# Ids and upper parts two tables ahead, layer 2 in halves, late steps between the steps of products

## The chip, the cores and the metric

The kernel runs on one core of one Trainium2 chip. The metric is the device time of one execution in microseconds (us). The engines are called as the profile calls them: PE is TensorE (PEld its weight loads), DVE is VectorE, ACT is ScalarE, POOL is GpSimd, SP is SyncE.

## The reference

A DLRM tower for 512 samples, in fp32:

```python
e = stack([tbl_f[ids[:, f]] for f in range(26)], axis=1)   # 512 x 26 rows of 128
T = concat([r_dense[:, None, :], e], axis=1)               # 27 items a sample
Z = einsum('bnd,bmd->bnm', T, T)[:, iu0, iu1]              # 351 products of pairs
h = concat([Z, r_dense], axis=1)                           # 479 columns
h = maximum(h @ W_top1 + b_top1, 0)                        # 512
h = maximum(h @ W_top2 + b_top2, 0)                        # 256
y = h @ W_top3                                             # 512 x 1
```

The 26 tables have 1000 to 125000 rows; twelve have 1000.

## The kernel before, in words

The rows of 16 tables are **gathered** by POOL: 64 indirect DMAs of 128 rows each (line 296), in the order of four tiles t of 128 samples and four groups q of four tables. PE turns each group of four (step TURN (t, q), line 340), and ACT, or DVE for odd q of tiles 2 and 3, copies the turned block into `items_t`, where an item of a sample is a column.

Ten of the tables of 1000 rows are **looked up** by products (step LOOKUP k). SP loads the ids, broadcast to all partitions (`wanted`, line 263), and the table as 128 x 1024 (`table`, line 264), each into one of three buffers; the load of table k waits until table k - 3 has been used by ACT and DVE (`chunk_done`, `hi_done`, `lo_done`). ACT makes `wanted_chunk`, the id less the partition's first row (line 531), and `table_hi`, the table rounded to fp32r (line 534). DVE makes eight one-hot matrices of 128 x 512 (line 463) and in two halves `table_lo`, the rest of the table (line 461). PE multiplies the eight chunks of `table_hi`, and then those of `table_lo`, with the one-hots into one bank of `found` (line 323). `found` has two buffers of two banks, so a pair of lookups shares one, and ACT copies a pair at a time into `items_t` (line 541). All but `table` and `wanted` have two buffers.

Then come, for each tile, four steps of **products** (GRAM (t, s), line 361): 64 short matmuls each, which go in turn to two banks of PSUM. DVE unloads the even steps and ACT the odd ones (lines 475 and 562). DVE transposes them (line 485) and packs the pairs with ACT (step PACK, lines 492 and 568); PE turns them (PAIRS, line 371); ACT copies them (line 573). LAYER1 follows in two halves (lines 380 and 386), then LAYER2 (line 400) and SCORE (line 409), each with a copy by ACT, or by DVE for half of the last tile. A LAYER2 of tile t > 0 waits for `y_moved`, the copy of the score before, as both share a bank.

Every engine works through the same list of steps, `ORDER`, in its own program, and waits on semaphores. `ORDER` is written by hand in `step_order`: lookups with one turn after each from k = 2 on, then the late part. On ACT, the step of lookup k first prepares table k + 1 and then, at odd k, copies the pair:

```python
def looked_up_block(k):
    if k + 1 < LOOKUPS:
        upper_part(k + 1)
    if k == pair_of_lookups(k)[-1]:
        act.wait_ge(lookup_done, k + 1)
        nc.scalar.copy(*found_views(k)).then_inc(found_moved, 1)
```

`upper_part(k)` waits for `lookup_done` of lookup k - 2, so table k + 1 is prepared after lookup k - 1 has ended.

Of the kernel before, what the change touches and what calls it, by code (L numbers as in the profile page):

```python
# [4 lines left out]
P = 128  # L5
BATCH = 512
TILES = BATCH // P
# [30 lines left out]
TABLE_BUFS = 3  # L38
WARM_UP = 22
# [12 lines left out]
def step_order():  # L52
# [3 lines left out]
    turns_from = 2  # L56
# [89 lines left out]
def dlrm_tower(nc, ids, ids_by_table, dense, tables, small_tables, w1_pairs, w1_dense, w2, small, out):  # L146
# [7 lines left out]
    with ExitStack() as ctx:  # L154
# [16 lines left out]
        one_hot = sb("one_hot", [P, 2, LOOKUP_CHUNKS, BATCH], f32r)  # L171
        minus_first_row = sb("minus_first_row", [P, 1])
# [39 lines left out]
        numbered = sem("numbered")  # L212
        chunk_done = sem("chunk_done")
# [4 lines left out]
        found_moved = sem("found_moved")  # L218
        w1_in = sem("w1_in")
# [82 lines left out]
        def _(pe):  # L302
# [7 lines left out]
            def lookup(k):  # L310
# [4 lines left out]
                for part, part_done in ((table_hi, hi_done), (table_lo, lo_done)):  # L315
                    if part is table_hi:
                        pe.wait_ge(part_done, k + 1)
                    for c in range(LOOKUP_CHUNKS):
# [4 lines left out]
                        last = nc.tensor.matmul(out_d, part[:, k % 2, c, :], one_hot[:, k % 2, c, :],  # L323
# [19 lines left out]
            def products(t, s):  # L343
                if s == 0:
# [45 lines left out]
            def layer2(t):  # L390
                if t == 0:
                    pe.wait_ge(w2_in, 16)
                else:

                    pe.wait_ge(y_moved, t)
                for j in range(H2_CHUNKS):
                    for c in range(H1_CHUNKS):
                        if j == 0:
                            pe.wait_ge(h1_moved[c], t + 1)
                        last = nc.tensor.matmul(h2_place(j), w2s[:, c, P * j:P * (j + 1)], h1_t[:, c, :],  # L400
                                                start=(c == 0), stop=(c == H1_CHUNKS - 1))
                    last.then_inc(h2_done, 1)
# [12 lines left out]
            do = {LOOKUP: lookup, DENSE: turn_dense, PAIRS: turn_pairs, LAYER2: layer2, SCORE: score}  # L415
            for kind, which in ORDER:
# [4 lines left out]
                elif kind == LAYER1:  # L421
                    layer1(*which)
                elif kind in do:
                    do[kind](which)

        def found_views(k):
            both = pair_of_lookups(k)
            first = TURNED + both[0]
            return items_t[:, :, first:first + len(both)], found[k // 2 % 2][:, 0:len(both), :].rearrange("d i b -> d b i")

# [20 lines left out]
        def _(dve):  # L451
            def one_hot_of(k):
# [3 lines left out]
                for c in range(LOOKUP_CHUNKS):  # L456
                    if c % HALF_CHUNKS == 1:
# [4 lines left out]
                                                table_hi[:, k % 2, half, :].bitcast(f32), ALU.subtract).then_inc(lo_done, 1)  # L462
# [39 lines left out]
            def layer2(t):  # L502
                for half in range(2):
                    if layer_engine(t, half) == "dve":
                        dve.wait_ge(h2_done, H2_CHUNKS * t + half + 1)
# [142 lines left out]
```

## Time and profile before

| what | value |
|---|---|
| median of 3 runs | 123.83 us (123.51 to 125.48) |
| the profiled execution | 124.17 us |
| its span in the trace | 122.4 us |
| busy PE / PEld | 101.8 us (83%) / 83.5 us (68%) |
| busy DVE / ACT / POOL | 58.1 / 47.0 / 65.7 us |
| mean granted clock of PE | 0.957 |

The span runs from the first to the last event of the trace. An engine's busy time is the sum over three parts with different limits: the lookups (to about 65 us), the late part with the products and layers, and the last tile. The 40 slices of the page show POOL busy to about 87 us and the DMA queues to about 60 us. The chain that ended last, as the page has it, reaches back only to 112.11 us and lies nearly all on PE.

### The profile page before, as it was taken

The page shows a single profiled execution, that of the slowest core. Times are in us where ns is not written, and L with a number is a line of the kernel's source. Part 1 is how long each engine was busy: PE and PEld are TensorE (multiplying, and loading weights), DVE is VectorE, ACT ScalarE, POOL GpSimd, SP SyncE. Part 2 cuts the span into 40 slices and gives each one's busy share as a digit, 9 for nine tenths or more (in the row PEclk, how much of TensorE's full clock was granted, in tenths as well). Part 3 has the DMA queues.
Part 4 walks back from the last instruction along what each step waited for, and adds up shares of the span by engine and source line. Part 5 has one row for each costly group of instructions (what it writes and reads, how often), then busy time and mean ns, then how long its engine had stood idle before and what let it go on. Part 6 is the DMA issues. An engine that isn't in the chain of part 4 may idle for free. (4 is left out here: it accounts for less than half of the span.)

```text
span 122.4 us, 3503 instructions
## 1 busy us (share of the span) xinstructions
PE 101.8 (83%) x1516; PEld 83.5 (68%) x1516; DVE 58.1 (47%) x153; ACT 47.0 (38%) x80; POOL 65.7 (54%) x73
## 2 busy tenths in 40 slices
PE   6974898988997999897897668999978479748991
PEld 6972575864883686685475557889967369638991
DVE  5108779859939978975801161070022340306111
ACT  0062343785397095387005142352521243214220
POOL 4877877888778877887877878787300000000000
PEclk9999589999999999999859999999999959999999
DMA  0758997893865398999221212121100000000000
GB/s 17 137 206 133 367 385 206 277 248 122 246 192 212 92 283 210 219 244 241 69 59 43 70 48 68 50 67 48 43 0 5 0 5 0 0 5 5 5 3 1
DMA packets 6968, 14.18 MB, mean 116 GB/s; under 512 B 1838, under 2 KB 2862, under 8 KB 6952
## 3 DMA queue, kind: packets, MB, share of 16 engines
q1 hardware_dynamic: 4760, 9.69, 28.3%
q0 software_dynamic: 2048, 4.20, 12.4%
q8 instruction: 12, 0.20, 0.7%
q10 hardware_dynamic: 144, 0.05, 0.2%
q14 instruction: 4, 0.03, 0.1%
HBM read 13.94 MB, written 0.00 MB: 114 GB/s over the span
## 5 line engine op out<-in xcount | busy, mean ns | idle before, releaser
L296 POOL DMA_INDIRECT rows<-tbl,index x64 | 64.6, 1010 | 20.2 <-issue 19.2
L463 DVE TENSOR_SCALAR one_hot<-wanted_chunk 128x512 fp32r<-128x512 f32 x80 | 30.7, 437 | 11.4 <-ACT wanted_chunk L531 11.4
L323 PE MATMUL found<-one_hot,table_hi 128*128 128x512 f32 x80 | 27.7, 465 | 6.7 <-DVE one_hot L463 5.1
L323 PEld LDWEIGHTS found<-one_hot,table_hi 128*128 128x128 f32 x80 | 15.1, 192 | 16.0 <-DVE one_hot L463 10.4
L323 PE MATMUL found<-one_hot,table_lo 128*128 128x512 f32 x80 | 22.0, 421 | 0.0
L361 PE MATMUL gram<-items_t 128*32 128x26 f32 x1024 | 12.8, 194 | 8.7 <-issue 8.4
L323 PEld LDWEIGHTS found<-one_hot,table_lo 128*128 128x128 f32 x80 | 16.7, 209 | 3.7
L361 PEld LDWEIGHTS gram<-items_t 128*32 128x32 f32 x1024 | 11.0, 109 | 10.9 <-issue 10.6
L461 DVE TENSOR_TENSOR table_lo<-table,table_hi 128x512 fp32r<-128x512 f32 x20 | 13.7, 683 | 4.0 <-ACT table_hi L534 4.0
L541 ACT COPY items_t<-found 128x1024 f32<-128x1024 f32 x5 | 7.3, 1455 | 19.4 <-PE found L323 19.4
L534 ACT CAST table_hi<-table 128x1024 fp32r<-128x1024 f32 x10 | 10.4, 1042 | 1.0 <-DMA table<-small_tables 1.0
L386 PE MATMUL found<-pairs_t,w1p 126*128 126x128 f32 x84 | 10.7, 277 | 0.0
L475 DVE COPY pair_by_n<-gram 128x208 f32<-128x208 f32 x8 | 3.0, 373 | 16.0 <-PE gram L361 16.0
L386 PEld LDWEIGHTS found<-pairs_t,w1p 126*128 126x128 f32 x84 | 10.2, 196 | 0.0
L554 ACT COPY items_t<-block 128x512 f32<-128x512 f32 x12 | 8.9, 739 | 3.4 <-PE block L340 3.4
L340 PE MATMUL block<-ident,rows 128*128 128x128 f32 x64 | 10.1, 284 | 0.0
L470 DVE COPY items_t<-block 128x512 f32<-128x512 f32 x4 | 2.9, 723 | 14.5 <-PE block L340 14.5
L531 ACT ACTIVATE wanted_chunk<-wanted,minus_first_row 128x512 f32<-128x512 int32 x10 | 7.2, 723 | 4.9 <-DMA wanted<-ids_by_table 3.3
L562 ACT COPY pair_by_n<-gram 128x208 f32<-128x208 f32 x8 | 2.7, 333 | 16.5 <-PE gram L361 16.5
L340 PEld LDWEIGHTS block<-ident,rows 128*128 128x128 f32 x64 | 7.9, 145 | 1.5 <-DVE items_t L470 0.3
L485 DVE STREAM_TRANSPOSE pair_by_b<-pair_by_n 128x448 f32<-128x448 f32 (+1 forms) x8 | 4.6, 607 | 8.5 <-ACT pair_by_n L562 8.5
L400 PE MATMUL found<-h_t,w2s 128*128 128x128 f32 x64 | 8.3, 280 | 0.1
(39 smaller groups left out, 67.1 us busy)
## 6 DMA issues: line engine op xcount, KB each, us to landing
table<-small_tables SPq DMA_DIRECT2D x10, 512.0 KB, 5.6
wanted<-ids_by_table SPq DMA_DIRECT2D x10, 256.0 KB, 4.6
rows<-tbl,index POOLq DMA_INDIRECT x64, 4.1
w1p<-w_pairs SPq DMA_DIRECT2D x1, 756.0 KB
w2s<-w SPq DMA_DIRECT2D x1, 512.0 KB, 14.3
rows<-dense SPq DMA_DIRECT2D x1, 256.0 KB, 6.6
w1d<-w_dense SPq DMA_DIRECT2D x1, 256.0 KB
index<-ids ACTq DMA_DIRECT2D x1, 52.0 KB, 1.8
```

What stands on the lines that cost most here:

```text
L296: pool.indirect_dma_start(rows[:, t, i, :], None, tables[ITEM_TABLE[i]][:, :], bass.IndirectOffsetOnAxis(ap=index[:, t, ITEM_TABLE[i]:ITEM ...
L323: last = nc.tensor.matmul(out_d, part[:, k % 2, c, :], one_hot[:, k % 2, c, :], start=(part is table_hi and c == 0), stop=(part is table_l ...
L340: last = nc.tensor.transpose(bank[:, k, :], rows[:, t, i, :], ident[:, :])
L361: last = nc.tensor.matmul(bank[SLOT * j:SLOT * (j + 1), k, :], sample, sample[:, 1:ITEMS], start=True, stop=True, tile_position=(0, SLOT * j))
L386: last = nc.tensor.matmul(place, w1p[:, c, P * j:P * (j + 1)], pairs_t[:, c, :], start=False, stop=(c == PAIR_CHUNKS - 1 and (j == chunks[ ...
L400: last = nc.tensor.matmul(h2_place(j), w2s[:, c, P * j:P * (j + 1)], h1_t[:, c, :], start=(c == 0), stop=(c == H1_CHUNKS - 1))
L461: nc.vector.tensor_tensor(table_lo[:, k % 2, half, :], table[:, k % TABLE_BUFS, half, :], table_hi[:, k % 2, half, :].bitcast(f32), ALU.su ...
L463: nc.vector.tensor_scalar(one_hot[:, k % 2, c, :], wanted_chunk[:, k % 2, :], float(c), None, ALU.is_equal).then_inc(one_hot_done, 1)
L531: nc.scalar.activation(wanted_chunk[:, k % 2, :], wanted[:, k % TABLE_BUFS, :], ACT.Identity, bias=minus_first_row[:, :]).then_inc(chunk_d ...
L534: nc.scalar.copy(table_hi[:, k % 2, :, :], table[:, k % TABLE_BUFS, :, :]).then_inc(hi_done, 1)
L541: nc.scalar.copy(*found_views(k)).then_inc(found_moved, 1)
L554: nc.scalar.copy(*turned_views(t, q)).then_inc(block_moved["act"], 1)
```

## The change

ACT prepares ids and upper parts two tables ahead: the step of lookup k makes `wanted_chunk` and `table_hi` of table k + 2. `table_hi` gets a third buffer for it. `wanted_chunk` keeps two, so it now waits for the one-hots of lookup k, and `table_hi` of table k + 2 for the end of lookup k - 1. The first row of a partition comes from POOL positive, and ACT negates it. The last pair's copy is split by tiles in two, and the first products wait for the first half alone. Turns begin after lookup 1 instead of lookup 2, so one more stands among the lookups. LAYER2 is two steps, one for each half of its 256 outputs. In the late part turns, halves of LAYER1 and LAYER2 and a SCORE stand between the steps of products.

```diff
+HI_BUFS = 3
 def step_order():
-        if k >= turns_from:            # turns_from = 2
+        if k >= 1:
             order.append(next(turns))
...
-    gram(0, 0, 1, 2, 3), turn()
+    gram(0, 0, 1), turn(), gram(0, 2, 3)
     gram(1, 0, 1), step(PAIRS, 0), gram(1, 2), layer1(0, 0), gram(1, 3), layer1(0, 1)
-    turn(), step(PAIRS, 1), step(LAYER2, 0), layer1(1, 0), turn(), step(SCORE, 0), layer1(1, 1), step(LAYER2, 1)
-    turn(), gram(2, 0, 1), step(SCORE, 1), gram(2, 2, 3), turn(), turn(), step(PAIRS, 2), turn()
-    layer1(2, 0, 1), turn()
-    gram(3, 0, 1, 2, 3), step(LAYER2, 2), step(PAIRS, 3), step(SCORE, 2)
-    layer1(3, 0, 1), step(LAYER2, 3), step(SCORE, 3)
+    turn(), step(PAIRS, 1), layer2(0, 0, 1), turn(), layer1(1, 0), gram(2, 0), layer1(1, 1), gram(2, 1), step(SCORE, 0)
+    layer2(1, 0, 1), gram(2, 2), turn(), gram(2, 3), turn(), step(SCORE, 1), step(PAIRS, 2), turn()
+    layer1(2, 0, 1), turn(), gram(3, 0, 1), layer2(2, 0), gram(3, 2, 3), layer2(2, 1), step(SCORE, 2), step(PAIRS, 3)
+    layer1(3, 0, 1), layer2(3, 0, 1), step(SCORE, 3)
...
-        table_hi = sb("table_hi", [P, 2, LOOKUP_CHUNKS, P], f32r)
+        table_hi = sb("table_hi", [P, HI_BUFS, LOOKUP_CHUNKS, P], f32r)
...
-            nc.gpsimd.iota(minus_first_row[:, :], pattern=[[0, 1]], base=0, channel_multiplier=-LOOKUP_CHUNKS,
+            nc.gpsimd.iota(first_row[:, :], pattern=[[0, 1]], base=0, channel_multiplier=LOOKUP_CHUNKS,
...
             def products(t, s):
-                        pe.wait_ge(found_moved, -(-LOOKUPS // 2))
+                        pe.wait_ge(found_moved, LOOKUPS // 2)
...
             def layer1(t, side):
                 if t == 0 and side == 0:
+                    pe.wait_ge(found_rest_moved, 1)
...
-            def upper_part(k):
+            def chunk_of(k):
                 if k >= 2:
-                    act.wait_ge(lookup_done, k - 1)
+                    act.wait_ge(one_hot_done, LOOKUP_CHUNKS * (k - 1))
                 act.wait_ge(wanted_in[k], 16)
                 nc.scalar.activation(wanted_chunk[:, k % 2, :], wanted[:, k % TABLE_BUFS, :], ACT.Identity,
                                      bias=minus_first_row[:, :]).then_inc(chunk_done, 1)
+
+            def upper_part(k):
+                if k >= HI_BUFS:
+                    act.wait_ge(lookup_done, k - HI_BUFS + 1)
                 act.wait_ge(table_in[k], 16)
-                nc.scalar.copy(table_hi[:, k % 2, :, :], table[:, k % TABLE_BUFS, :, :]).then_inc(hi_done, 1)
+                nc.scalar.copy(table_hi[:, k % HI_BUFS, :, :], table[:, k % TABLE_BUFS, :, :]).then_inc(hi_done, 1)
 
             def looked_up_block(k):
-                if k + 1 < LOOKUPS:
-                    upper_part(k + 1)
-                if k == pair_of_lookups(k)[-1]:
+                if k + 2 < LOOKUPS:
+                    chunk_of(k + 2)
+                    upper_part(k + 2)
+                if k % 2:
                     act.wait_ge(lookup_done, k + 1)
-                    nc.scalar.copy(*found_views(k)).then_inc(found_moved, 1)
+                    if k < LOOKUPS - 1:
+                        nc.scalar.copy(*found_views(k)).then_inc(found_moved, 1)
+                    else:
+                        nc.scalar.copy(*found_views_of(slice(0, TILES // 2), k)).then_inc(found_moved, 1)
+                        nc.scalar.copy(*found_views_of(slice(TILES // 2, TILES), k)).then_inc(found_rest_moved, 1)
...
             act.wait_ge(numbered, 1)
-            upper_part(0)
+            nc.scalar.activation(minus_first_row[:, :], first_row[:, :], ACT.Identity, scale=-1.0).then_inc(negated, 1)
+            act.wait_ge(negated, 1)
+            for k in range(2):
+                chunk_of(k)
+                upper_part(k)
```

On PE, DVE and ACT `layer2(t)` became `layer2(t, half)`, with the same instructions and waits for its half; the wait for `y_moved` stands before the first half.

## Rows read from the trace of the kernel before

**Rows 1.** The view of waits; columns: in total, times, longest, in us.

```profile
DVE one_hot L463 <- ACT wanted_chunk L531: 11.4, 6, 5.6
...
PE gram L361 <- issue: 8.4, 8, 1.8
```

**Rows 2.** The timeline of PE; columns: start, length in us, idle time before.

```profile
22.08 0.60 PE L333 MATMUL block<-ident,rows 128*128 128x128 f32 x4
...
43.21 2.09 PE L323 MATMUL found<-one_hot,table_hi 128*128 128x512 f32 x8
...
47.33 1.75 PE L323 MATMUL found<-one_hot,table_hi 128*128 128x512 f32 x5
...
64.39 0.60 PE L340 MATMUL block<-ident,rows 128*128 128x128 f32 x4
65.71 3.59 PE L361 MATMUL gram<-items_t 128*32 128x26 f32 x230 [0.72 <-issue]
```

**Rows 3.** The timeline of ACT.

```profile
7.07 1.28 ACT L531 ACT_TABLE_LOAD   x1 [7.07 <-DMA wanted<-ids_by_table]
...
14.92 1.04 ACT L534 CAST table_hi<-table 128x1024 fp32r<-128x1024 f32 x1 [0.84 <-DMA table<-small_tables]
...
23.29 0.58 ACT L546 COPY dense_t<-block 128x512 f32<-128x512 f32 x1
...
32.67 2.00 ACT L541 COPY items_t<-found 128x1024 f32<-128x1024 f32 x1 [3.56 <-PE found L323]
...
35.11 0.72 ACT L531 ACTIVATE wanted_chunk<-wanted,minus_first_row 128x512 f32<-128x512 int32 x1
...
64.59 1.02 ACT L541 COPY items_t<-found 128x1024 f32<-128x1024 f32 x1 [6.67 <-PE found L323]
```

**Rows 4.** The timeline of DVE.

```profile
18.10 0.68 DVE L461 TENSOR_TENSOR table_lo<-table,table_hi 128x512 fp32r<-128x512 f32 x1
...
22.16 0.68 DVE L461 TENSOR_TENSOR table_lo<-table,table_hi 128x512 fp32r<-128x512 f32 x1
...
35.93 0.43 DVE L463 TENSOR_SCALAR one_hot<-wanted_chunk 128x512 fp32r<-128x512 f32 x1 [1.64 <-ACT wanted_chunk L531]
```

**Rows 5.** The timeline of SP: DMA issues.

```profile
23.30 0.43 SPq L264 DMA_DIRECT2D table<-small_tables  x1
...
44.55 0.47 SPq L270 DMA_DIRECT2D w1p<-w_pairs  x1
```

**Rows 6.** The view of the tile table.

```profile
DMA to landing us min/median/max: 5.3/5.6/9.1
```

**Rows 7.** The tile rows, issues from 45 to 51 us.

```profile
DMA to landing us min/median/max: 7.5/8.5/9.9
```

**Rows 8.** The timeline of POOL: the gather that ends group (1, 3).

```profile
44.74 0.95 POOL L296 DMA_INDIRECT rows<-tbl,index  x1 [0.30 <-issue]
```

**Rows 9.** The timeline of PE in the late part.

```profile
95.90 0.45 PE L361 MATMUL gram<-items_t 128*32 128x26 f32 x30 [1.56 <-issue]
...
99.42 1.11 PE L340 MATMUL block<-ident,rows 128*128 128x128 f32 x4
...
105.94 1.80 PE L361 MATMUL gram<-items_t 128*32 128x26 f32 x172 [0.87 <-issue]
109.57 0.94 PE L361 MATMUL gram<-items_t 128*32 128x26 f32 x84 [1.82 <-issue]
110.44 2.05 PE L400 MATMUL found<-h_t,w2s 128*128 128x128 f32 x16
```

**Rows 10.** The page: busy time by engine; DMA queue of instructions.

```profile
PE 101.8 (83%) x1516; PEld 83.5 (68%) x1516; DVE 58.1 (47%) x153; ACT 47.0 (38%) x80; POOL 65.7 (54%) x73
...
q8 instruction: 12, 0.20, 0.7%
```

**Rows 11.** Stretches of 1 us: busy us by engine, clock, DMA share, GB/s.

```profile
99.00:100.00 1.00, 1.00 (x6) 0.66 (x5) 0.36 (x1) 0.48 (x1) 0.00 (x0) 0.50 0.08 16
...
107.00:108.00 1.00, 0.75 (x72) 0.62 (x61) 0.11 (x1) 0.33 (x1) 0.00 (x0) 1.00 0.05 16
```

More of the change, by code:

```diff
@@ L212, in dlrm_tower @@
         numbered = sem("numbered")
+        negated = sem("negated")
         chunk_done = sem("chunk_done")
@@ L314, in lookup @@
                 out_d = found[k // 2 % 2][:, k % 2, :]
-                for part, part_done in ((table_hi, hi_done), (table_lo, lo_done)):
+                for part, part_done, at in ((table_hi, hi_done, k % HI_BUFS), (table_lo, lo_done, k % 2)):
                     if part is table_hi:
@@ L322, in lookup @@
                             pe.wait_ge(one_hot_done, LOOKUP_CHUNKS * k + c + 1)
-                        last = nc.tensor.matmul(out_d, part[:, k % 2, c, :], one_hot[:, k % 2, c, :],
+                        last = nc.tensor.matmul(out_d, part[:, at, c, :], one_hot[:, k % 2, c, :],
                                                 start=(part is table_hi and c == 0),
@@ L388, in layer1, with layer2 @@
                     last.then_inc(h1_done, 1)
[L390 to L402, printed above, removed]
+            def layer2(t, j):
+                if j == 0:
+                    if t == 0:
+                        pe.wait_ge(w2_in, 16)
+                    else:
+                        pe.wait_ge(y_moved, t)
+                for c in range(H1_CHUNKS):
+                    if j == 0:
+                        pe.wait_ge(h1_moved[c], t + 1)
+                    last = nc.tensor.matmul(h2_place(j), w2s[:, c, P * j:P * (j + 1)], h1_t[:, c, :],
+                                            start=(c == 0), stop=(c == H1_CHUNKS - 1))
+                last.then_inc(h2_done, 1)
             def score(t):
@@ L414, in _ @@
                 nc.tensor.matmul(gram[0][:, 0:P], zeros[:, :], zeros[:, :], start=True, stop=True)
-            do = {LOOKUP: lookup, DENSE: turn_dense, PAIRS: turn_pairs, LAYER2: layer2, SCORE: score}
+            do = {LOOKUP: lookup, DENSE: turn_dense, PAIRS: turn_pairs, SCORE: score}
             for kind, which in ORDER:
@@ L422, in _ @@
                     layer1(*which)
+                elif kind == LAYER2:
+                    layer2(*which)
                 elif kind in do:
@@ L429, in found_views, with found_views_of @@
             return items_t[:, :, first:first + len(both)], found[k // 2 % 2][:, 0:len(both), :].rearrange("d i b -> d b i")
+        def found_views_of(tiles, k):
+            dst, src = found_views(k)
+            return [x.rearrange("d (p t) i -> d p t i", t=TILES)[:, :, tiles, :] for x in (dst, src)]
         def turned_views(t, q):
@@ L500, in layer1, with layer2 @@
                         nc.vector.tensor_scalar(h1_t[:, j, :], h1_place(t, j)[0], b1[:, j:j + 1], 0.0, ALU.add, ALU.max).then_inc(h1_moved[j], 1)
[L502 to L505, printed above, removed]
-                        nc.vector.tensor_scalar(h2_t[:, half, :], h2_place(half), b2[:, half:half + 1], 0.0, ALU.add, ALU.max).then_inc(h2_moved[half], 1)
+            def layer2(t, half):
+                if layer_engine(t, half) == "dve":
+                    dve.wait_ge(h2_done, H2_CHUNKS * t + half + 1)
+                    nc.vector.tensor_scalar(h2_t[:, half, :], h2_place(half), b2[:, half:half + 1], 0.0, ALU.add, ALU.max).then_inc(h2_moved[half], 1)
             def score(t):
@@ L513, in _ @@
             nc.vector.memset(items_t[:, :, ITEMS:SLOT], 0.0).then_inc(pads_done, 1)
-            do = {LOOKUP: one_hot_of, PACK: pack, LAYER2: layer2, SCORE: score}
+            do = {LOOKUP: one_hot_of, PACK: pack, SCORE: score}
             for kind, which in ORDER:
@@ L521, in _ @@
                     layer1(*which)
+                elif kind == LAYER2:
+                    layer2(*which)
                 elif kind in do:
@@ L580, in layer1, with layer2 @@
                         nc.scalar.activation(h1_t[:, j, :], h1_place(t, j)[0], ACT.Relu, bias=b1[:, j:j + 1]).then_inc(h1_moved[j], 1)
-            def layer2(t):
-                for half in range(2):
-                    if layer_engine(t, half) == "act":
-                        act.wait_ge(h2_done, H2_CHUNKS * t + half + 1)
-                        nc.scalar.activation(h2_t[:, half, :], h2_place(half), ACT.Relu, bias=b2[:, half:half + 1]).then_inc(h2_moved[half], 1)
+            def layer2(t, half):
+                if layer_engine(t, half) == "act":
+                    act.wait_ge(h2_done, H2_CHUNKS * t + half + 1)
+                    nc.scalar.activation(h2_t[:, half, :], h2_place(half), ACT.Relu, bias=b2[:, half:half + 1]).then_inc(h2_moved[half], 1)
             def score(t):
@@ L594, in _ @@
             act.wait_ge(numbered, 1)
-            upper_part(0)
-            do = {LOOKUP: looked_up_block, DENSE: dense_block, PACK: pack_square, PAIRS: turned_pairs, LAYER2: layer2, SCORE: score}
+            nc.scalar.activation(minus_first_row[:, :], first_row[:, :], ACT.Identity, scale=-1.0).then_inc(negated, 1)
[3 more added lines that the diff above has]
+                upper_part(k)
+            do = {LOOKUP: looked_up_block, DENSE: dense_block, PACK: pack_square, PAIRS: turned_pairs, SCORE: score}
             for kind, which in ORDER:
@@ L603, in _ @@
                     layer1(*which)
+                elif kind == LAYER2:
+                    layer2(*which)
                 elif kind in do:
```

8 lines of the change are left out of this document (6 added, 2 removed).

## The prediction, made blind

> **What bounds the kernel now.** I read the view of waits first, then the timelines of PE, ACT, DVE, SP and POOL, and the page's chain last, since it covers only the last 8 us. In the waits the reader is to see two large lines: DVE's one-hots wait 11.4 us for ACT's `wanted_chunk`, and PE's products wait 8.4 us for "issue" [rows 1].
>
> The first is a ring. PE ends lookup 3, ACT copies the pair (32.67, after 3.56 us of waiting), turns to a block, and only at 35.11 makes the ids of the next table; DVE starts its first one-hot at 35.93, after 1.64 us idle [rows 2, 3, 4], and PE then waits for one-hots. From the dense block at 22.08 to the turn that follows lookup 9, at 64.39, there are eight lookups in 42.31 us: 5.3 us each [rows 2]. Where it isn't held up, PE needs 4.12 us for a lookup with its turn (43.21 to 47.33), and DVE 4.06 us, from the second `table_lo` of one lookup (18.10) to that of the next (22.16) [rows 2, 4]. So PE loses over 1 us a lookup to an order of work on ACT, and no engine is full.
>
> The late part, from the first product at 65.71, takes 122.4 - 65.71 = 56.7 us and is PE's own work, with gaps. Of the 8.4 us, 0.72 is the wait for the last copies at 65.71, and 0.87 each before tiles 2 and 3 the wait for DVE's turned block (one of the two is shown) [rows 1, 2, 9]. The other five, 8.4 - 0.72 - 1.74 = 5.9 us, fall in the middle of runs of products: 1.56 at 95.90, 1.82 at 109.57 [rows 9]. PE has 2 x 1516 instructions with its loads, and the instruction queue brought 12 packets: 253 instructions or 126.5 matmuls each [rows 10]. Between the ends of the stalls' runs in rows 9 PE issues 30 products, 12 transposes of turns, 3 of pairs, 32 of LAYER1 and 172 products, hence 30 + 4 x 2 + 3 + 4 + 32 + 4 + 172 = 253 matmuls, which is two packets. And in the microsecond from 107, 16 GB/s (16 KB) move, though POOL has long ended, just ahead of the stall's end at 109.57 [rows 11, 9]. I take these five for waits for instructions. The product 126.5 before the stall is the 45th of the 172, at 105.94 + 45 x 10.5 ns = 106.4, so a packet can't be passed in under 109.57 - 106.4 = 3.2 us.
>
> **The change part by part.**
>
> *Lookups.* ACT now prepares table k + 2 once the one-hots of k are out, ahead of the pair's copy. DVE then starts lookup k + 1 without a pause, and PE's own 4.12 us decide, as 4.06 is less. Lookup 1 still ends at 22.08: its `table_hi` at 14.92 waited 0.84 us for its table, and SP's loads there are not moved [rows 2, 3]. For the same reason the 1.28 us of table load that the negation pulls ahead of the first ids (7.07) buy nothing past lookup 1; at best 1.3, and I take 0 [rows 3]. The negation itself lies in ACT's idle 7.07 us. The dense block and the new turn take 0.60 us each by their rows, of which the last part overlaps with what follows: 0.35 each, an estimate, and lookup 2 starts at 22.08 + 0.70 = 22.78 [rows 2]. Seven lookups with turns bring PE to 22.78 + 7 x 4.12 = 51.62, so the turn of group (1, 3) is due at 51.27.
>
> What is late next? **Tables:** a table's issue follows the start of DVE's second `table_lo` by 1.14 us (22.16, 23.30), some 3.5 us after that lookup began [rows 4, 5]; its `table_hi` (1.04 us) must be ready 0.4 us into the lookup three later. So the period P must satisfy 3P + 0.4 = 3.5 + landing + 1.1, or P = (4.2 + landing)/3. The median landing of 5.6 us gives 3.3, no limit; a limit needs over 8.1, and one of ten tables had 9.1 [rows 6]. ACT, with about 1.8 us for a table, 0.6 for a block and at most 2.0 for a pair in two periods, keeps up [rows 3]. **Gathers:** POOL isn't changed, so the gather that ends group (1, 3) is still issued near 44.74 [rows 8]. But the weights, issued at 44.55, are queued behind table 9, and come earlier with it: second `table_lo` of lookup 6 at 22.16 + 4 x 4.06 = 38.4, table 9 at 39.5, weights at 40.0 [rows 4, 5]. Gathers issued in the 6 us after the weights landed 7.5 to 9.9 us later, the later ones sooner [rows 7]. The gather at 44.74 is 4.7 us behind the new issue; I take 8.0, and it lands at 52.7. PE waits 1.4 us (between 1.0 and 3.4 by the ends of that row). Lookup 9 then runs from 53.05 to 56.8. The next group, issued to about 50, lands by then.
>
> *First products.* ACT's copy began 0.20 us after PE's turn and took 1.02 [rows 2, 3]. The half copy is 512 columns, as is the 0.58 us copy at 23.29 [rows 3]. So the first product is at 56.8 + 0.2 + 0.6 + 0.1 = 57.7, against 65.71: **-8.0 us**.
>
> *Late part, against 56.7.* One turn fewer: -0.35. LAYER1 now stands between the last turn of tile 2 and its first product: -0.87; tile 3 keeps its wait. Spreading: I count packets of 126.7 through the new order. The five stalls become: about 1 us in tile 0 (123 products at tile 0's 15.6 ns, 3.59/230, and a turn: 2.3 of 3.2), 1.7 in tile 1, none or little where a half of LAYER1 or LAYER2 and more lies in the packet (16 such matmuls take 2.05), and 0.95 in tile 3 (119 products and half of LAYER2, 2.25 of 3.2) [rows 2, 9]. That is 3.6 against 5.9. But the 3.2 was read after POOL's end; with gathers running a fetch may be slower, so of 2.3 I take -1.5, bounds 0 and -2.3. Clock: near 99.42 PE is granted 0.50, its lower level of 1.2 GHz, after the stall before 95.90, and a turn takes 1.11 instead of 0.60 [rows 2, 9, 11]; its neighbours pay alike. The stall should go, so I take -1.0, bounds 0 and -1.5. New wait: SCORE 0 now stands right before LAYER2 of tile 1, which waits for ACT's copy of the score, one column; between 0 and the 0.87 of a whole block, nearer to 0: +0.3. Behind it in PE's queue is everything, for PE is the path. SCORE 2 before PAIRS 3 in the last tile waits on ACT, but PAIRS waits for DVE's packing anyway: 0. Two steps for LAYER2 have the same instructions: 0. Sum **-3.4**, so 53.3.
>
> On the fetches the Trainium skill speaks against this change (Runtime: NRT & Kernel Launch, Instruction fetch mechanics): the sequencer fetches the next block while it executes the current one, and a boundary costs little that shows. By that the five stalls would be something else, and moving steps between products would return none of the 1.5 us: 113.9. The 16 KB at 107 and the even spacing of 126.5 don't agree with it.
>
> **Sum.** 57.7 + 53.3 = 111.0 us of span. The profiled execution took 124.17, 1.77 outside its span of 122.4, which gives 112.8; the median is 0.34 lower: **112.4 us**.
>
> **The rivals.** *The late part returns nothing* but its turn: stalls move, the clock falls elsewhere. For: PE still meets as many packets; against: the block before tile 2 is plainly gone. 112.4 + 3.05 = 115.4. *Tables bind:* denser loads land at 9.1 instead of 5.6. For: DMA is fuller; against: loads are evenly spaced now. P = 4.43, eight lookups: +2.5, 114.9. *The lookahead does nothing*, as DVE is held by `lookup_done` instead: only the late part and the half copy gain, 123.83 - 3.4 - 0.4 = 120.0. Against: rows 4 name ACT. *Slower:* ACT stands in order, so a late table now holds up the pair's copy and the turned blocks queued behind `table_hi`, and with them PE. This decides from a landing of 8.1 us; to pass 126.3 it must cost 13.9 us over eight lookups, P = 5.87, a landing of 13.4 us for every table. No row of a table comes near (9.1), so it has little chance: about 127.
>
> **How the numbers follow.** Forecast 0.64, with its own range of 110 to 114.5 (gather wait from 0 to 3.4, late part from -1.5 to -5). Late part nothing 0.15, tables 0.10, lookahead nothing 0.04, slower 0.03; 0.04 for a cover better than I see, below 110. The range of 109.8 to 116.8 takes in the first three and leaves out some 0.12. Two per cent of 123.83 is 2.5 us, about what a measurement of this kernel can tell from no change (its runs spread over 2.0). All but the slower case and part of the lookahead case are below 121.4: faster 0.93, same 0.04, slower 0.03.
>
> **What the profile after would show.** DVE's wait for `wanted_chunk` at a few us in all; PE's lookups 4.1 apart from 22.8; a PE wait of 1 to 3 us before the turn near 51, with the rows as its releaser; the first product near 57.7; at most 4.5 us of "issue" within runs of products. Wrong would make it: a PE wait for `table_hi` in each lookup, a long clock drop between 57 and 65, or turns that wait for gathers beyond group (1, 3).

## The result and the profile after

The median is 116.66 us (116.24 to 117.26, four runs), beside 124.32 (123.51 to 125.48) for the kernel before on the same chip: a ratio of 0.9408 [0.9325, 0.9492]. It is faster, as forecast, but by 7.7 us where 11.4 were forecast, and above the forecast's own range of 110 to 114.5. The profiled execution took 116.52 us with a span of 114.7. Some executions are slow ones: ratios (95% interval in brackets) leave them out, and as the profiles of e1, e2 and e8 come from such executions, a stretch read from these tends to be long.

The waits of the kernel after, in the order of the view (engine, line, releaser; us in total, times, longest):

```profile
PE gram L367 <- issue: 4.9, 5, 2.0
...
DVE one_hot L477 <- ACT wanted_chunk L547: 3.9, 1, 3.9
...
PE block L346 <- DMA rows<-tbl,index: 1.7, 1, 1.7
...
PE found L408 <- ACT y L616: 0.5, 1, 0.5
```

DVE's wait for the ids has gone from 11.4 us in six waits [rows 1] to one, that before the first table. PE's wait for issue is down from 8.4 to 4.9. PE has a new wait, for gathered rows, and a small one for the score's copy. PE's timeline (start, length, line, operation, count, idle time before it and its releaser) shows where they lie:

```profile
20.78 0.60 PE L339 MATMUL block<-ident,rows 128*128 128x128 f32 x4
...
33.87 2.08 PE L329 MATMUL found<-one_hot,table_hi 128*128 128x512 f32 x8
...
37.97 2.09 PE L329 MATMUL found<-one_hot,table_hi 128*128 128x512 f32 x8
...
47.74 0.63 PE L346 MATMUL block<-ident,rows 128*128 128x128 f32 x4 [1.74 <-DMA rows<-tbl,index]
...
56.87 1.73 PE L367 MATMUL gram<-items_t 128*32 128x26 f32 x128 [0.29 <-issue]
...
59.15 1.21 PE L367 MATMUL gram<-items_t 128*32 128x26 f32 x93
61.44 1.68 PE L367 MATMUL gram<-items_t 128*32 128x26 f32 x127 [1.08 <-issue]
65.08 0.74 PE L367 MATMUL gram<-items_t 128*32 128x26 f32 x36 [1.96 <-issue]
65.75 0.90 PE L377 MATMUL block<-ident,pairs 128*126 128x128 f32 x3
...
68.68 2.77 PE L394 MATMUL found<-pairs_t,w1p 126*128 126x128 f32 x12
...
72.76 1.50 PE L394 MATMUL found<-pairs_t,w1p 126*128 126x128 f32 x12
74.10 0.60 PE L346 MATMUL block<-ident,rows 128*128 128x128 f32 x4
...
84.15 2.05 PE L408 MATMUL found<-h_t,w2s 128*128 128x128 f32 x16 [0.52 <-ACT y L616]
...
89.80 0.30 PE L377 MATMUL block<-ident,pairs 128*126 128x128 f32 x1 [0.72 <-ACT pairs L594]
90.58 0.44 PE L377 MATMUL block<-ident,pairs 128*126 128x128 f32 x2 [0.48 <-DVE pairs L506]
...
91.70 0.77 PE L388 MATMUL found<-dense_t,w1d 128*128 128x128 f32 x4
92.27 2.77 PE L394 MATMUL found<-pairs_t,w1p 126*128 126x128 f32 x12
...
96.90 0.60 PE L346 MATMUL block<-ident,rows 128*128 128x128 f32 x4
98.37 1.30 PE L367 MATMUL gram<-items_t 128*32 128x26 f32 x128 [0.87 <-issue]
...
101.91 1.02 PE L367 MATMUL gram<-items_t 128*32 128x26 f32 x93 [0.71 <-issue]
```

Lookups follow each other at 33.87 and 37.97, 4.10 us apart, where they took 5.3 [rows 2]. The turn at 47.74 waits 1.74 us for its rows. The first product is at 56.87, against 65.71 before [rows 2] and 57.7 in the forecast. Part of this is luck: lookup 1 ended at 20.78 in this execution, 1.30 us earlier than forecast, which isn't the change's doing, as other profiles with the change show (e3). In e3, e4, e10 and e11, which share these lookups and loads, lookup 1 ended at 21.88 to 22.17 and the first product came at 57.14 to 57.27, still ahead of the forecast. So the miss is all behind it. From the first product to the end there are 114.7 - 56.87 = 57.8 us, where 53.3 were forecast and the kernel before had 56.7. **The late part didn't get shorter, it got 1.1 us longer.**

The late rows say why. The same 12 matmuls of LAYER1 on `w1p` take 1.50 us at 72.76 and 2.77 at 68.68 and 92.27. The windows (us, then busy time with count of PE, weight loads, DVE, ACT and POOL, granted clock, DMA share, GB/s) of the kernel after:

```profile
64.00:65.00 1.00, 0.00 (x0) 0.00 (x0) 0.76 (x8) 0.00 (x0) 0.72 (x1) 0.85 0.21 61
...
66.00:67.00 1.00, 1.00 (x34) 0.67 (x37) 0.00 (x0) 0.50 (x2) 0.69 (x2) 0.50 0.20 57
...
92.00:93.00 1.00, 1.00 (x7) 1.00 (x7) 0.00 (x0) 0.63 (x1) 0.00 (x0) 0.50 0.00 0
```

In the microsecond from 64 PE has nothing to issue (the stall of 1.96 us that ends at 65.08), and in it the granted clock falls, at 64.7. From there to 71.5, and again from 92.0 to 95.4, it is 0.50, the level of 1.2 GHz, though PE is busy in all of this from 65.08 on. That makes about 10 us at the lower level. The late part before had some 3.4 (98.1 to 101.5), around the turn of 99.42 [rows 9, 11]. This and the second fall after lie at the same place of the program, PAIRS 2 and LAYER1 of tile 2, next to waits at PAIRS 2 of 0.72 and 0.48 us after and this one before:

```profile
98.55 0.93 PE L371 MATMUL block<-ident,pairs 128*126 128x128 f32 x3 [1.17 <-ACT items_t L554]
```

In the late part the fall at 64.7 is new.

**A ledger of the late part**, from all idle times on PE's timelines of both kernels, the first product's own left out. The waits for issue are 0.88, 1.42, 0.26, 0.87, 1.56, 0.87 and 1.82 before, and 1.08, 1.96, 0.87 and 0.71 after; those for ACT and DVE are 0.21, 1.17, 0.33 and 0.45 before, and 0.45, 0.52, 0.72, 0.48, 0.19, 0.73 and 0.44 after.

| | before | after | change | forecast |
|---|---|---|---|---|
| waits for issue, in products | 7.68 | 4.62 | -3.06 | -2.37 |
| waits for ACT and DVE | 2.16 | 3.53 | +1.37 | +0.3 |
| the rest: PE's own work and the end | 46.9 | 49.7 | +2.8 | -1.35 |
| sum | 56.7 | 57.8 | +1.1 | -3.4 |

The stalls shrank by more than I had taken. PE's own work, which has four transposes fewer, grew. The theory to test: the new order's stalls, which follow each other in tiles 0 and 1 (1.08 and 1.96 us within 6 us), let the clock fall, and the falls eat the gain. The rivals: the new late order is itself worse and only the lookups gain; or the five stalls are no waits for instructions at all; or gathers and weights in flight, not the clock, are what slows PE.

### The profile page after: what moved, and what is told of

Read it like the earlier page. It is cut to its first block and busy times, and to the rows that moved or that the text cites. A ratio compares the mean times of both kernels' runs of the same rounds, so it can differ in the third digit from the quotient of the medians.

```text
span 114.7 us, 3513 instructions
## 1 busy us (share of the span) xinstructions
PE 99.1 (86%) x1516; PEld 84.9 (74%) x1516; DVE 57.9 (50%) x153; ACT 48.3 (42%) x82; POOL 65.5 (57%) x73
## 5 line engine op out<-in xcount | busy, mean ns | idle before, releaser
L329 PE MATMUL found<-one_hot,table_hi 128*128 128x512 f32 x80 | 23.0, 420 | 2.2 <-DVE one_hot L477 2.0
L329 PE MATMUL found<-one_hot,table_lo 128*128 128x512 f32 x80 | 19.9, 391 | 0.0
L329 PEld LDWEIGHTS found<-one_hot,table_hi 128*128 128x128 f32 x80 | 14.4, 188 | 7.4 <-DVE one_hot L477 3.9
L329 PEld LDWEIGHTS found<-one_hot,table_lo 128*128 128x128 f32 x80 | 15.0, 188 | 3.2
L367 PEld LDWEIGHTS gram<-items_t 128*32 128x32 f32 x1024 | 11.6, 114 | 7.3 <-issue 6.6
L475 DVE TENSOR_TENSOR table_lo<-table,table_hi 128x512 fp32r<-128x512 f32 x20 | 13.6, 679 | 2.3 <-ACT table_hi L555 2.3
L394 PE MATMUL found<-pairs_t,w1p 126*128 126x128 f32 x84 | 13.2, 318 | 0.1
L394 PEld LDWEIGHTS found<-pairs_t,w1p 126*128 126x128 f32 x84 | 12.5, 232 | 0.3 <-ACT pairs_t L599 0.3
L606 ACT ACTIVATE h_t<-found,smalls 128x128 f32<-128x128 f32 x13 | 4.1, 363 | 13.6 <-PE found L394 13.6
L422 PE MATMUL gram<-zeros 128*128 128x128 f32 x44 | 7.9, 364 | 1.0 <-POOL zeros L287 1.0
L422 PEld LDWEIGHTS gram<-zeros 128*128 128x128 f32 x44 | 7.7, 277 | 1.0 <-POOL zeros L287 1.0
```

Of the source, the lines that this page charges most:

```text
L329: last = nc.tensor.matmul(out_d, part[:, at, c, :], one_hot[:, k % 2, c, :], start=(part is table_hi and c == 0), stop=(part is table_lo a ...
L367: last = nc.tensor.matmul(bank[SLOT * j:SLOT * (j + 1), k, :], sample, sample[:, 1:ITEMS], start=True, stop=True, tile_position=(0, SLOT * j))
L394: last = nc.tensor.matmul(place, w1p[:, c, P * j:P * (j + 1)], pairs_t[:, c, :], start=False, stop=(c == PAIR_CHUNKS - 1 and (j == chunks[ ...
L422: nc.tensor.matmul(gram[0][:, 0:P], zeros[:, :], zeros[:, :], start=True, stop=True)
L475: nc.vector.tensor_tensor(table_lo[:, k % 2, half, :], table[:, k % TABLE_BUFS, half, :], table_hi[:, k % HI_BUFS, half, :].bitcast(f32), ...
```

## The experiments

Line numbers in the rows are those of each kernel. Fillers, below, are matmuls whose result nothing reads.

**e1: the new lookups with the late order of before.** The order of the kernel before, the rest of the change kept:

```
  gram(0, 0, 1, 2, 3)
  gram(1, 0, 1), PAIRS 0, gram(1, 2), layer1(0, 0), gram(1, 3), layer1(0, 1)
  ... turns, layer2(0), layer1(1), SCORE 0, layer2(1) and so on in the old places
```

> The changed kernel with the late part in the order of before (the turn of group (2, 0) stays among the lookups). Theory (clock): the changed kernel's late part, 57.8 us against 56.7 before and 53.3 forecast, lost what its order won to TensorE's lower clock level, granted from 64.9 to 71.5 and from 92.0 to 95.2. Then the old order here has its stalls in products back (5 to 6 us in sum against 3.8) and its time goes with the us spent at the lower level: with some 3.5 us of it, as before, a late part of 56.3 and 115.0 us; with none, 113.5. Rival (order): the new order itself costs, by its new waits for the score copy (0.5) and before SCORE 2 (0.7); then the old order wins 1 to 2 us here with no difference in the clock: 115 us, with the lower level in the same places. Both: first product within 0.6 us of 56.9.

Measured: 120.21 us (119.37 to 121.16), ratio 0.9717 [0.9626, 0.9808]. This is longer than any theory had it. Two of its stalls on PE's timeline, and a window of the same run:

```profile
67.14 0.45 PE L368 MATMUL gram<-items_t 128*32 128x26 f32 x31 [2.45 <-issue]
...
105.25 1.33 PE L368 MATMUL gram<-items_t 128*32 128x26 f32 x84 [1.90 <-issue]
```

```profile
69.00:70.00 1.00, 1.00 (x20) 0.94 (x10) 0.38 (x1) 0.00 (x0) 0.89 (x1) 0.50 0.27 66
```

Its stalls sum to 7.5 us (1.48, 2.45, 1.69, 1.90) and the lower clock to 13.6. The first product came at 58.33, later than expected, as the wait for rows was 2.38 us. The late part is 119.4 - 58.33 = 61.1 us. So beside these lookups the old order is 3.3 us worse than the new by these two profiles, and 2.7 us or more by the times (119.37 at the least against a median of 116.66). The new order is no loss, and the rival that it costs time falls. How much of this is the order's own and how much the 13.6 us at the lower clock against 10, e1 doesn't tell. The old order's late part had 56.7 us in the kernel before: behind the new lookups it became longer, with more time at the lower clock.

**e2: the late order alone**, with the lookups of before.

```
- HI_BUFS = 3
+ HI_BUFS = 2
- act.wait_ge(one_hot_done, LOOKUP_CHUNKS * (k - 1))
+ act.wait_ge(lookup_done, k - 1)
- chunk_of(k + 2), upper_part(k + 2)
+ chunk_of(k + 1), upper_part(k + 1)
- if k >= 1: a turn behind lookup k
+ if k >= 2: a turn behind lookup k, and one more ahead of the first products
  and the ids' negative base from an iota, as before
```

> The changed kernel with the lookups of before (one table ahead, two buffers of upper parts, turns from lookup 2 on with one before the first product, negative first rows from GpSimd). Theory (clock): first product near 66; the late order's worth shows by itself, between -3.4 us (no fall of the clock) and +1 (two falls as in the changed kernel): 121 to 125 us, with the us at the lower level telling which. Rival (order): the new order costs 1 to 2 us whatever the clock: 125 to 126. Rival (the lookahead is all of the gain) gives 124.

Measured: 123.3 us (120.92 to 123.97) beside 123.33. The runs are too spread for an interval, so whether the order helps by itself is open. In the profile the late part is 56.7 us with 10.2 at the lower clock, much like the 10 of the kernel after. Its fastest execution, 120.92 us, had a mean granted clock of 0.971, the profiled one, 123.79 us, 0.93.

**e3: the ids' negative base from an iota**, so that ACT has no negation in front (one execution).

```
- nc.gpsimd.iota(first_row[:, :], ..., base=0, channel_multiplier=LOOKUP_CHUNKS, ...)
+ nc.gpsimd.iota(minus_first_row[:, :], ..., base=0, channel_multiplier=-LOOKUP_CHUNKS, ...)
- nc.scalar.activation(minus_first_row[:, :], first_row[:, :], ACT.Identity, scale=-1.0)
```

> The changed kernel with negative first rows from GpSimd again, so the table load stands behind the wait for the first ids. Its lookup 1 ended at 20.8 us against 22.1 before, where 0 was forecast from this edit. Theory (the edit bought nothing, DMA and the clock near 13 us set the start): lookup 1 ends at 21.5 to 22.1, as in three further runs that have the edit (21.6 to 21.9), and the time is within 1.5 us of the changed kernel. Rival (the table load was worth 1.3): it ends at 22.1 or later and all that follows comes 1.3 us later than in the changed kernel.

Measured: 116.0 us, span 114.2. The dense block behind lookup 1:

```profile
22.17 0.60 PE L337 MATMUL block<-ident,rows 128*128 128x128 f32 x4
```

It stands at 20.78 in the profile of the kernel after. But the nine other experiments that have the negation show it between 21.58 and 22.09, and it was 22.08 before [rows 2]. The early start of that one profile isn't the edit's. Against the median of these nine, 21.88, the edit buys 0.3 us; with one execution of each, that isn't told apart from nothing, and the run without the edit in e2 has 21.94. By the letter, 22.17 is what the rival named (22.1 or later), but what follows didn't come 1.3 us later: the first product is at 57.16 and the time below the median of the kernel after. So 0 was a good value. In that profile the granted clock is 1.00 from 8 to 21 us, where e3 and the kernel before have 0.50 from 13 to 16; but e1 has 1.00 there too and stands at 21.58. So why one profile starts early stays open.

**e4: fillers in the gaps.** Three ahead of the last products of tile 0 and four ahead of each of the first two steps of tile 1, some 0.3 us each (0.96 for three), and eight half as wide around PAIRS 2:

```
+ def fill(count, columns=BATCH):
+   for c in range(count):
+     nc.tensor.matmul(found[1][:, 0, BATCH - columns:BATCH], table_hi[:, 0, c, :],
+                      one_hot[:, 1, c, 0:columns], start=True, stop=True)
  products(0, 3): + fill(3)
  products(1, 0), products(1, 1): + fill(4) each
  turn_pairs(2): + fill(5, 256) before the wait for square_packed,
                   fill(3, 256) before the wait for pairs_packed
```

> The changed kernel with products that nobody reads: 3 of 128x512 before the last step of tile 0, 4 before each of the first two steps of tile 1, and 8 of 128x256 where PAIRS 2 waits. They lie in the gaps in which TensorE waits for instructions or for the packing, and go to a bank that is free then. Theory (clock): the gaps before the two falls are filled, so the fall at 65 goes (-2.9 us) or both go (-4.3 us): 113.8 or 112.3 us. Rival (order, or the clock as a mere companion): the clock falls in the same places, 116.7 us or up to 1 us more.

Measured: 113.05 us (112.46 to 113.59), ratio 0.9159 [0.9083, 0.9234], apart from the interval of the kernel after. PE's timeline and the windows of e4:

```profile
59.51 0.75 PE L371 MATMUL gram<-items_t 128*32 128x26 f32 x64
60.19 0.96 PE L377 MATMUL found<-one_hot,table_hi 128*128 128x512 f32 x3
61.09 0.43 PE L371 MATMUL gram<-items_t 128*32 128x26 f32 x26
61.77 0.54 PE L371 MATMUL gram<-items_t 128*32 128x26 f32 x38 [0.26 <-issue]
62.24 1.20 PE L377 MATMUL found<-one_hot,table_hi 128*128 128x512 f32 x4
...
66.34 0.55 PE L390 MATMUL block<-ident,pairs 128*126 128x128 f32 x3
...
68.23 1.70 PE L407 MATMUL found<-pairs_t,w1p 126*128 126x128 f32 x12
...
72.53 0.60 PE L346 MATMUL block<-ident,rows 128*128 128x128 f32 x4
...
89.92 0.61 PE L401 MATMUL found<-dense_t,w1d 128*128 128x128 f32 x4
...
93.49 0.60 PE L346 MATMUL block<-ident,rows 128*128 128x128 f32 x4
```

```profile
66.00:67.00 1.00, 1.00 (x64) 0.79 (x54) 0.00 (x0) 0.25 (x2) 0.94 (x1) 1.00 0.32 82
...
91.00:92.00 1.00, 1.00 (x11) 1.00 (x11) 0.00 (x0) 0.03 (x1) 0.00 (x0) 1.00 0.00 0
```

The same work, with no idle time shown in it: from PAIRS 0 to the next turn of rows it took 74.10 - 65.75 = 8.35 us in the kernel after and 72.53 - 66.34 = 6.19 here. LAYER1 of tile 2 went from 5.20 (91.70 to 96.90) to 3.57 (89.92 to 93.49). That is 2.2 and 1.6, together 3.8 us, with 1.00 granted where it was 0.50. The other executions agree: the mean granted clock was 0.983 to 0.985 in all four of e4, and 0.941 to 0.955 in all four of the kernel after. The rival of transfers in flight falls: e4 moves 82 GB/s in the microsecond from 66 at 1.00, more than the 57 of the kernel after at 0.50, and in the second fall of the kernel after nothing moves (0 GB/s from 92). The clock theory holds: the change's missing time is mostly the two falls. Work that computes nothing made the kernel 3.6 us faster. It costs little there, because it stands ahead of a wait: the first stall is 0.26 us where it was 1.08, and the second doesn't show.

**e5: the stalls moved.** Sixteen tiny matmuls on zeros ahead of the turn of group (1, 2). The trace has 32 matmuls for them, as it has 1548 on PE in place of 1516, each with its load:

```
+ for _ in range(16):
+   nc.tensor.matmul(gram[0][0:SLOT, 0:PARTNERS], zeros[:, 0:SLOT],
+                    zeros[:, 0:PARTNERS], start=True, stop=True)
```

> The changed kernel with 16 tiny products (32 matmuls in two passes, 32 columns) put ahead of the turn of group (1, 2), where TensorE waits 1.7 us for gathered rows. Theory (instructions come in packets of 126.5 matmuls): the stalls in the runs of products move 32 products ahead: after 61 instead of 93 of the second half of tile 0, and the next 127 matmuls later, near the 60th product of tile 1. Rival (the stalls are waits for the unloading of the product banks, or anything tied to the step): they stay after 93 products and 92 in tile 1. Time within 1.5 us of 116.7.

Measured (one execution): 120.67 us, span 118.8. PE's timeline:

```profile
60.77 0.81 PE L370 MATMUL gram<-items_t 128*32 128x26 f32 x61
62.51 1.63 PE L370 MATMUL gram<-items_t 128*32 128x26 f32 x128 [0.93 <-issue]
66.49 0.80 PE L370 MATMUL gram<-items_t 128*32 128x26 f32 x67 [2.35 <-issue]
...
70.06 0.32 PE L370 MATMUL gram<-items_t 128*32 128x26 f32 x7 [1.34 <-issue]
```

Nothing that these products read or wait for was touched. Yet the first stall, after 93 products of its run in the kernel after, now comes after 61, that is 32 earlier; the next follows 128 products later (127 before), and the one after that 67 products, 3 transposes of pairs and 57 products later, again 127 matmuls, inside a run that had none. In e4, too, the first stall comes after 64 products, 3 fillers and 26 products, 93 matmuls in all. The stalls sit at fixed places of PE's instruction stream: they are waits for instructions. By the Trainium skill (Runtime: NRT & Kernel Launch, Instruction fetch mechanics) crossing such a boundary is mostly hidden. In these runs of 13 ns products it isn't: the three cost 0.93, 2.35 and 1.34 us. The time missed its range of 1.5 us either way, as the first product came 1.6 us later, and moving the stalls made them longer and the fall with them (67.6 to 74.4, and another from 108.6 to 112.0, behind a stall of 1.81 us in LAYER2).

**e6: the weights in six small loads** behind tables 4 to 9, in place of one run of loads at the end:

```
  after table k, k >= 4:
+   weight(k - 4)    # w1p in three parts, w1d, w2s in two halves
```

> The changed kernel with the weights of the layers cut into six loads, one issued behind each of the tables 4 to 9, in place of all of them behind table 9. Theory (TensorE's wait of 1.7 us for gathered rows near 47 us comes from gathers that queue with the weights, as forecast): the wait goes or falls below 0.5, gathers issued from 38 to 47 us land within 6 us instead of 7 to 8, tables land within 8.1 us, and the first product comes 1.2 to 1.7 us earlier; the time then falls by as much only if the clock's falls behind it stay as they are: 115 to 116 us. Rival (the gathers are late by their own pace): the wait stays at 1 to 2.4 us. Rival (spread weights make the tables late): TensorE waits for upper parts in several lookups, 117 to 119.

Measured: 115.69 us (114.09 to 117.48), ratio 0.9369 [0.9265, 0.9473], not told apart from the kernel after. The landing of gathers issued from 38.2 to 41, in the kernel after (its weights were issued at 38.75) and then in e6:

```profile
DMA to landing us min/median/max: 7.4/7.9/8.0
```

```profile
DMA to landing us min/median/max: 5.4/5.6/6.0
```

PE's timeline of e6 has no wait for rows any more:

```profile
50.99 0.60 PE L354 MATMUL block<-ident,rows 128*128 128x128 f32 x4
...
55.98 1.76 PE L375 MATMUL gram<-items_t 128*32 128x26 f32 x128 [0.29 <-issue]
```

So the weights did delay the gathers, and spreading them brings the first product 0.9 us forward (1.2 to 1.3 against e4, e10 and e11, whose lookup 1 ended when that of e6 did, at 21.8 to 21.9). The wait for rows is in all eight profiles with the weights in one place behind these lookups (0.65 to 2.68 us) and in none of the three with them spread (e6, e7, e9). The tables pay for it: their median landing is 7.3 us and the longest 8.1, where the kernel after had 5.4 and 7.2. The window from 66 still has 0.50; that from 92 has 1.00.

**e7: e4 and e6 together.**

```
+ fill(...) of e4
+ weight(k - 4) of e6
```

> The changed kernel with both the products that nobody reads (as in the run with them alone, 113.05 us) and the weights in six loads. Theory (the two causes are separate): the sum of both, 111.3 to 112.3 us, with no fall of the clock after 20 us and no wait for rows over 0.5. Rival (what the weights give back is taken by a wait for rows one or two turns later): 113 us.

Measured: 112.39 us (112.3 to 113.59), ratio 0.9137 [0.9041, 0.9234], just above the range expected. Span 110.5, first product 56.19, no wait for rows, no fall behind the lookups; PAIRS 0 to the turn took 5.72 us (65.29 to 71.01; 8.35 in the kernel after).

**e8: the fillers with the old late order.** The order of e1, three and four fillers at the products of tiles 0 and 1 as in e4, and six half-wide ones at (2, 3), (3, 2) and (3, 3).

```
  order of e1
+ fill(3), fill(4), fill(4), fill(6, 256) x3 and those of PAIRS 2
```

> The changed kernel with the late part in the order of before, and products that nobody reads ahead of the stalls of that order (tile 0, tile 1, the last steps of tiles 2 and 3, and PAIRS 2). It shows what the late order is worth at the full clock. Theory (forecast): the old order at the full clock takes 1.5 to 2.7 us longer than the new one with fillers, for its stalls and its wait before tile 2: 114.6 to 115.8 us. Rival (the order is worth nothing, all is the clock): 113 us, as the new order with fillers.

Measured: 118.58 us (116.3 to 120.04), ratio 0.9481 [0.9349, 0.9613], slower than expected. There was no fall behind the lookups. The late part is 58.5 us against 54.6 in e4. So with the clock at its upper level the new order is ahead by 3.9 us, less what the additional fillers of e8 take. Those at (2, 3), (3, 2) and (3, 3) take 2.9 us of PE's time in its trace and leave 0.87 and 1.11 us of the stalls that e1 has there (1.69 and 1.90). So the order is worth between 1.0 and 3.9 us at the upper clock by this profile, and as the times of e8 spread over 3.7 us, it isn't shown more closely.

**e9: an order mended by the ledger**, on e7: the waits for ACT and DVE had grown, so SCORE 0 goes half a LAYER1 further from LAYER2, and half of LAYER2 stands before PAIRS 2 in place of five fillers. SCORE 1 moves behind the first half of LAYER1 of tile 2.

```
- layer1(1, 0), gram(2, 0), layer1(1, 1), gram(2, 1), step(SCORE, 0)
- layer2(1, 0, 1), gram(2, 2), turn(), gram(2, 3), turn(), step(SCORE, 1), step(PAIRS, 2), turn()
- layer1(2, 0, 1), turn(),
+ layer1(1, 0), gram(2, 0), step(SCORE, 0), layer1(1, 1), gram(2, 1)
+ layer2(1, 0), gram(2, 2), turn(), gram(2, 3), turn(), layer2(1, 1), step(PAIRS, 2), turn()
+ layer1(2, 0), step(SCORE, 1), layer1(2, 1), turn(),
  turn_pairs(2):
-   fill(5, 256)
```

> The run with fillers and spread weights (112.39 us), with two steps of its order moved: SCORE 0 stands one half of LAYER1 earlier, so LAYER2 of tile 1 need not wait for the score copy (0.3 to 0.6 us), and the second half of LAYER2 of tile 1 stands ahead of PAIRS 2, in place of five of the eight fillers there. Theory (with the clock kept up, the late part is again the sum of its pieces, so a move is worth what its row says): -0.3 to -0.6 for the score and -0.5 to -0.9 for the half layer: 111.0 to 111.7 us. Rival (other waits take it back, or the clock falls near 92 us without the five fillers): 112.4 us or more.

Measured: 111.94 us (111.52 to 112.32), ratio 0.9088 [0.8982, 0.9193]. It is the fastest of the study, apart from the kernel after by its interval, which overlaps that of e7, and just above the range expected.

```profile
85.07 1.06 PE L427 MATMUL found<-h_t,w2s 128*128 128x128 f32 x8
86.56 0.30 PE L396 MATMUL block<-ident,pairs 128*126 128x128 f32 x1 [0.44 <-ACT pairs L613]
```

LAYER2 has no wait for the score's copy, and PAIRS 2 waits 0.44 us ahead of its first transpose, where it was 0.72 and then 0.48. Two new stalls for instructions (0.36 and 0.43) take part of that back.

**e10 and e11: which filler does it?** e10 has those around PAIRS 2 alone; e11 has eleven wide ones in a row, but behind the gaps, at the turn of group (2, 2). One execution each.

```
e10:  turn_pairs(2): fill(5, 256), fill(3, 256)
e11:  turn (2, 2), after the wait for its rows: fill(5), fill(5), fill(1)
```

> The changed kernel with the eight fillers of 128x256 where PAIRS 2 waits, and none in tiles 0 and 1. Theory (each fall follows the gaps just before it): the clock still falls after the stalls of tile 1, near 65 to 70 us, and not near 92: 115 to 116 us. Rival (the falls come at random or by the kernel's history): both stay or both go.

> The changed kernel with the eleven fillers of 128x512 that stood in the gaps of tiles 0 and 1 put behind them, ahead of the turn of group (2, 2), where TensorE has no gap: the same added work in another place. Theory (the fillers helped by keeping TensorE busy in the gaps): the clock falls near 65 us as in the changed kernel, and the fillers cost their 2.4 us: 117.5 to 119.5 us. Rival (added work anywhere in the late part keeps the clock up): no fall, 115 us.

Measured: 114.1 us (span 112.3) and 117.18 (115.4), single executions both, 0.9 and 0.3 us below the ranges expected. The windows of e10, then of e11:

```profile
66.00:67.00 1.00, 1.00 (x36) 0.85 (x26) 0.00 (x0) 0.33 (x1) 0.94 (x1) 0.50 0.23 66
...
92.00:93.00 1.00, 1.00 (x11) 1.00 (x10) 0.00 (x0) 0.00 (x0) 0.00 (x0) 1.00 0.00 0
```

```profile
66.00:67.00 1.00, 1.00 (x34) 0.84 (x26) 0.00 (x0) 0.33 (x1) 0.69 (x2) 0.50 0.18 53
...
92.00:93.00 1.00, 0.52 (x3) 0.29 (x3) 0.97 (x8) 0.00 (x0) 0.00 (x0) 1.00 0.00 0
```

Where the stalls of tiles 0 and 1 aren't filled the first fall is there (65.6 to 69.0 in e10, 64.9 to 71.7 in e11), and the fillers of e11, 2.77 us of PE's time after the gaps, don't prevent it. Over the study the fall behind the stalls of tiles 0 and 1 is in all eight profiles without fillers at those stalls (the kernel after, e1, e2, e3, e5, e6, e10, e11; later by what the lookups are later) and in none of the four with them (e4, e7, e8, e9). The second fall, at PAIRS 2, is less plain: none of the five profiles with fillers there has it (e4, e7, e8, e9, e10), but neither have e5, e6 and e11, where nothing was put into these gaps.

Taken together, in the profiles with these lookups and this late order (e5 and e11 left out, whose moved stalls or added work would count in), the late part is the longer the more of it runs at the lower level: 54.6 and 54.3 us with none (e4, e7), 55.2 with 3.4 (e10), 56.3 and 57.0 with 6.8 (e6, e3), and 57.8 with 10.2 (the kernel after).

## Why the prediction was right in sign and wrong in size

- **Lookups, right.** The ring through ACT is gone: 4.10 us apart, forecast 4.12. Tables didn't bind: none took longer than 7.2 us in this profile, below the 8.1 worked out as the limit.
- **Start edit, right at 0** as far as can be told: e3 gives 0.3 us from single executions. The early start of the profile is luck.
- **Gathers, right in cause and size.** The wait of 1.74 us (forecast 1.4) came at the turn of group (1, 2), not (1, 3). The weights went out at 38.75, not 40.0, so they met earlier gathers; this goes with the early start. In six other profiles with these loads (e3, e4, e5, e8, e10, e11), whose lookup 1 ended at 21.88 to 22.17, the wait is at (1, 3), as forecast, 0.65 to 2.68 us. e6 took the wait away by moving the weights alone.
- **First product, right:** 56.87, forecast 57.7, with 1.30 us of luck in the start and 0.3 more than forecast in the wait for rows; 57.14 to 57.27 in e3, e4, e10 and e11.
- **Fetch stalls, right in cause, a little too careful.** 1.08 + 1.96 + 0.71 = 3.75 us, forecast 4.4 of 5.9; e5 shows what they are. By the Trainium skill (Runtime: NRT & Kernel Launch, Instruction fetch mechanics), where such boundaries are mostly hidden, they would have stayed where they were.
- **Block before tile 2, right:** the products of 79.64 wait for nothing; tile 3 keeps 0.87.
- **New waits, too small.** The wait for `y` was 0.52 (forecast 0.3). SCORE 2, priced at nothing, waits 0.73, though PAIRS 3 loses its 0.33 in turn. The other waits of pairs grew by 0.46. In all +1.4 against +0.3.
- **Clock, the step that failed.** "The stall should go, so I take -1.0, bounds 0 and -1.5." The stall at 95.90 did go, but the fall that I tied to it did not: it is at the same place of the program in the kernel after (92.0 to 95.4), where PE still waits 0.72 and 0.48 us at PAIRS 2 for the packing. Before, a wait of 1.17 us stood there too, in which that fall began (98.1), and I left it out. Nor did I look for falls that would come, and set the bound at 0, though I had forecast stalls of 1 and 1.7 us in tiles 0 and 1 myself. Behind these two (1.08, 1.96) there is a new fall of 6.8 us. The two falls cost 3.8 to 4.2 us by the same work in e4 and e7 (2.2 to 2.6 for the first, 1.6 for the second by e4). Against next to nothing left in the forecast, this is most of the 4.5 us by which the late part is longer than 53.3; the grown waits are 1.1, and the stalls give 0.7 back. With no fall the late part is 54.6 and 54.3 us in e4 and e7, their fillers included; what it would be without both, no run shows.

The forecast's rival "the late part returns nothing" (115.4) described the outcome best. Its half sentence, "the clock falls elsewhere", had the cause, at too small a price. Among its signs of being wrong the prediction named a long clock drop between 57 and 65; this one began at 64.7.

**What stays open.** The kernel before has the same pair of stalls in tiles 0 and 1 (0.88 and 1.42 us) and no fall there; it had fallen at 60.6 to 64.0, just ahead of them:

```profile
70.18 0.43 PE L361 MATMUL gram<-items_t 128*32 128x26 f32 x26 [0.88 <-issue]
...
73.83 0.45 PE L361 MATMUL gram<-items_t 128*32 128x26 f32 x31 [1.42 <-issue]
```

So stalls in these places are not enough by themselves, and how long or how near each other they must be isn't shown. Why the second fall comes in the kernel after, e1, e2 and e3, but not in e5, e6 and e11, no run tells. And the order alone (e2) wasn't resolved, nor its worth at the upper clock (e8).

## What to carry to other kernels

When a change shortens or moves a stall in a run of small matmuls, price the granted clock of the work behind it at both levels: stalls of 1.1 and 2.0 us here cost 2.2 to 2.6 us more in the eight us after them. Count where the instruction stream's packets fall in the new order, and put wide work there, even work that nothing reads (e4). And when loads come earlier, ask which transfers they now travel beside: six small loads in place of one block took gathers from 7.9 us to 5.6 (e6).

## What the runs showed that I had not expected

- A filler that computes nothing pays: 113.05 against 116.66 us, with the granted clock at 1.00 (2.4 GHz) through a stretch that had 0.50 (1.2 GHz).
- The longest waits for instructions came while gathers ran: 2.35 and 2.45 us in e5 and e1, where the longest of the kernel before was 1.82, after the last gather [rows 9]. From the end of one wait to the end of the next 3.64 us passed in the kernel after (61.44 to 65.08) and 3.98 in e5 (62.51 to 66.49), where the forecast had worked out 3.2. That the gathers are the reason isn't shown.
- Behind the new lookups, which end earlier, the old late order took longer: 61.1 us in e1, 56.7 in the kernel before.
